# Attention's matrix engine order: the probability matmuls of a step split into halves, one half ahead of the projections and one behind them

## The chip, the cores and the metric

The kernel runs on one NeuronCore of one Trainium2 chip. The metric is the device time of one execution in microseconds. Engine names: PE is TensorE (matmul), PEld its weight loads, DVE VectorE, ACT ScalarE, POOL GpSimd, SP SyncE, which issues most DMAs.

## The reference

The input is (4, 16, 512, 512) in float32. Layer 0 is a depthwise 3x3 convolution, then window attention (8x8 windows, 2 heads of 8 channels) with residual, then an MLP of 64 hidden channels with exact GELU and residual. Layers 1 to 3 are each two 3x3 convolutions of 16 channels with a ReLU between and a residual. The change touches the attention alone:

```
qkv = (win @ qkv_w.T + qkv_b)            # win: B_ windows x 64 tokens x 16 channels
q, k, v = (qkv[0] * hd ** (-0.5), qkv[1], qkv[2])
attn = jax.nn.softmax(jnp.einsum('bhnd,bhmd->bhnm', q, k), axis=-1)
out = jnp.einsum('bhnm,bhmd->bhnd', attn, v)
x = shortcut + (out @ proj_w.T + proj_b)
```

## The kernel before

The program runs stage after stage: borders, the depthwise convolution, attention, MLP, three residual layers. Attention works on 128 units (`UNITS`), each a stack of 8 image row blocks by 128 columns, that is 16 windows across by 8 blocks. The units are software-pipelined: in the step loop for unit `u`, PE makes q, k and v of `u` and `u-1`, the scores of `u-1` whose maximum is wanted, the transposed scores of `u-2` whose exponent is wanted, and the weighting by the probabilities of `u-2` (its last quarter with `u-3`). The first 6 units (`UN`) and the last ones are written out; between them a hardware loop runs 20 rounds of 6 units each. Each engine has its own instruction stream; only semaphores tie them together, so the order in which PE does its work is exactly the order written in `step`.

A unit has 8 steps (`STEPS`), i = 0 to 7. In every step PE issues, in this order:

- `score_t` (line 604, 16 matmuls, tile 98x64) and `score` (line 588, 8 matmuls, tile 32x128). The first waits for the exponent of the step before (ACT, line 708), the second for the maximum of the step before (DVE, line 777).
- the matmuls that carry few instructions or that wait for other engines: `qk_job` in steps 0 to 3 (lines 531, 532, 535: three matmuls of 512 columns), `turn` in 0 and 4 (557), `v_job` in 4 and 5 (549, 12 matmuls), `spread_inv` in 2 and 6 (569, 16 matmuls, which wait for DVE's reciprocals of the sums, line 788).
- in even steps `weigh` (line 624, probabilities times v), in odd steps `add_up` (line 636, the sums of the probabilities): 32 float32 matmuls in the program, 64 records in the trace, on tiles of 128 rows by 32 columns, spread over the four column groups.
- in steps 3 and 7 `project` (575, two records of 512 columns).

`weigh` ends with `pv_done`, on which ACT's copy `o_out` (721) waits; `add_up` ends with `sums_done`, on which DVE's `invert` (784 to 788) waits. `qk_job` j waits for `qk_low` of j-1: ACT copies the high half (688), DVE makes the low half (762) and two masked copies (767), then j+1 may overwrite the PSUM bank. `spread_inv` is late if `invert` is.

Of the kernel before, what the change touches and what calls it, by code (L numbers as in the profile page):

```python
# [87 lines left out]
def within(t, first, end):  # L88

    return not isinstance(t, int) or first <= t < end  # L90
# [174 lines left out]
SB = P // C  # L265
# [6 lines left out]
UNITS = IMAGES * BPI // SB * UPS  # L272
HALF = 512
HALVES = 2
# [9 lines left out]
UN = 6  # L284
STEPS = WIN // 2
# [68 lines left out]
def attention(nc, w_d, wqkv, bqkv, x, z):  # L354
# [4 lines left out]
    with ExitStack() as ctx:  # L359
# [34 lines left out]
        v_done, v_ready, t_done, probs_ready = (sem(n) for n in ("v_done", "v_ready", "t_done", "probs_ready"))  # L394
        pv_done, sums_done, inv_ready, spread_done = (sem(n) for n in ("pv_done", "sums_done", "inv_ready", "spread_done"))
        inv_whole, inv_high, o_ready, att_ready = (sem(n) for n in ("inv_whole", "inv_high", "o_ready", "att_ready"))
# [7 lines left out]
        has_c = lambda u: within(u, 2, UNITS + 2)  # L404
        has_rest = lambda u: within(u, 3, UNITS + 3)
# [113 lines left out]
        def _(pe):  # L519
            pe.wait_ge(prepared, 1 + 2 * HEADS)  # L520

            def qk_job(u, c, j):
                which, half = (1, 1, 0, 0)[j], j % 2
                if j == 0:
                    pe.wait_ge(x_high, u + 1)
                    if has_s(u) and within(u, 2, UNITS):
                        pe.wait_ge(v_ready, 2 * (u - 1))
                else:
                    pe.wait_ge(qk_low, 4 * u + j)
                tokens = slice(half * HALF, (half + 1) * HALF)  # L530
                nc.tensor.matmul(misc[0][:, :], wqkv[:, 0, which, :], xh[c % 2][:, 0, tokens], start=True, stop=False)
                nc.tensor.matmul(misc[0][:, :], wqkv[:, 1, which, :], xh[c % 2][:, 0, tokens], start=False, stop=False)
                if j == 0:
                    pe.wait_ge(x_low, u + 1)
                nc.tensor.matmul(misc[0][:, :], wqkv[:, 0, which, :], xh[c % 2][:, 1, tokens], start=False, stop=True).then_inc(qk_done, 1)
# [17 lines left out]
            def turn(count, half):  # L553
                pe.wait_ge(max_ready, STEPS // 2 * count)
                if not isinstance(count, int) or count > 3:
                    pe.wait_ge(z_ready, count - 3)
                nc.tensor.matmul(misc[1][0:HEADS * PAIRS * WPH, 0:P], top[half][:, :, :].rearrange("q k w -> q (k w)"),
                                 eye16[:, :], start=True, stop=True).then_inc(turned, 1)
# [14 lines left out]
            def project(count):  # L573
                pe.wait_ge(att_ready, count)
                nc.tensor.matmul(misc[1][:, :], proj[:, :], att[:, :], start=True, stop=True).then_inc(projected, 1)

            def score(u, c, i):
                b, half = (c - 1) % 2, i // 4
                if i == 0:
                    pe.wait_ge(masked, 4 * u)  # L580
                if i > 0 or within(u, 2, UNITS + 1):
                    pe.wait_ge(max_ready, STEPS * (u - 1) + i)
                for j in range(4):
                    w = 4 * (i // 2 % 2) + j
                    for bank in range(2):
                        p = 2 * (i % 2) + bank
                        rows = slice(2 * C * p, 2 * C * (p + 1))
                        last = nc.tensor.matmul(scores[:, bank, j * P:(j + 1) * P],  # L588
                                                sided[b][rows, half, w, :, :].rearrange("k a n -> k (a n)"),
                                                headed[b][rows, half, w, :, :].rearrange("k h m -> k (h m)"), start=True, stop=True)  # L590
                last.then_inc(s_done, 1)

            def score_t(u, c, k, i):
                s, half = (c - 2) % 2, i // 4
                if i % 4 == 0:
                    pe.wait_ge(stack_in[half][s], 16 * STACK_LOADS * (floor(c, k, -2, 2) + 1))
                    pe.wait_ge(rows_in[half], 64 * (u - 1))
                if i > 0 or within(u, 3, UNITS + 2):
                    pe.wait_ge(probs_ready, STEPS * (u - 2) + i)
                for j in range(2):  # L600
                    w = (2 * i + j) % WPH
                    for p in range(PAIRS):
                        for h in range(HEADS):
                            last = nc.tensor.matmul(scores_t[h * TOK:(h + 1) * TOK, j, p * P:(p + 1) * P],  # L604
                                                    ks[s][:, h, half, p, w, :], qs[s][:, :, half, p, w, :],
                                                    start=True, stop=True)
                last.then_inc(t_done, 1)

            block_of = lambda quad, t: probs[(2 * quad + t // 2) % NPROBS][:, t % 2, :]

            def weigh(v, c, quad):

                second = quad % 2
                pe.wait_ge(probs_ready, STEPS * v + 2 * quad + 2)
                if quad == 0:
                    pe.wait_ge(v_ready, 2 * v + 2)
                if second == 0 and (quad > 0 or within(v, 1, UNITS)):
                    pe.wait_ge(o_ready, HALVES * v + quad // 2)
                for t in range(4):
                    at = (4 * second + t) * TOK  # L620
                    for side in range(2):
                        for p in range(PAIRS):
                            g = 2 * p + side
                            last = nc.tensor.matmul(weighted[2 * C * p:2 * C * (p + 1), at:at + TOK],  # L624
                                                    vt[c % 2][:, 4 * quad + t, 2 * C * g - C * side:2 * C * (g + 1) - C * side],
                                                    block_of(quad, t)[:, g * TOK:(g + 1) * TOK], start=(side == 0), stop=(side == 1))
                last.then_inc(pv_done, 1)

            def add_up(v, quad):

                second = quad % 2
                if second == 0 and (quad > 0 or within(v, 1, UNITS)):
                    pe.wait_ge(inv_whole, HALVES * v + quad // 2)
                for g in range(SB):
                    for t in range(4):
                        last = nc.tensor.matmul(sums[2 * C * t:2 * C * (t + 1), 0:TOK], marks[:, second, g, :],  # L636
                                                block_of(quad, t)[:, g * TOK:(g + 1) * TOK],
                                                start=(second == 0 and g == 0), stop=(second == 1 and g == SB - 1))
                last.then_inc(sums_done, 1)

            def step(u, c, k):
                for i in range(STEPS):
                    if has_c(u):
                        score_t(u, c, k, i)
                    if has_s(u):
                        score(u, c, i)
                    if i < 4 and has_x(u):
                        qk_job(u, c, i)
                    if i == 0 and has_c(u):
                        turn(HALVES * (u - 1), 1)  # L650
                    if i == 2 and has_rest(u):
                        spread_inv(HALVES * (u - 2), HALVES * (u - 1) if has_c(u) else None)
                    if i == 4 and has_s(u):
                        turn(HALVES * (u - 1) + 1, 0)
                    if i in (4, 5) and has_s(u):
                        v_job(u, c, i - 4)
                    if i == 6 and has_c(u):
                        spread_inv(HALVES * (u - 2) + 1, HALVES * (u - 1) + 1 if has_s(u) else None)
                    if i == 0 and has_rest(u):
                        weigh(u - 3, (c - 3) % UN, 3)  # L660
                    if i == 1 and has_rest(u):
                        add_up(u - 3, 3)
                    if i in (2, 4, 6) and has_c(u):
                        weigh(u - 2, (c - 2) % UN, i // 2 - 1)
                    if i in (3, 5, 7) and has_c(u):
                        add_up(u - 2, i // 2 - 1)
                    if i == 3 and has_rest(u):
                        project(HALVES * (u - 2))
                    if i == 7 and has_c(u):
                        project(HALVES * (u - 2) + 1)  # L670
            run(pe, step)

        @block.scalar
# [770 lines left out]
```

## Time and profile before

| | us |
|---|---|
| median of 3 runs | 8471.33 (8462.7 to 8475.82) |
| the profiled execution | 8498.01, its span 8496.3 |
| attention within the span | some 866 to 4505, 128 units |
| mean granted TensorE clock | 0.964 |

Times in a row are microseconds from the start of the span unless marked ns. "Idle before" is the idle time of an engine ahead of a group of instructions and what ended it; "issue" means that nothing the profile shows was waited for. A timeline row that ends in no bracket followed its predecessor on that engine without a gap.

### The profile page before, as it was taken

What the parts mean: (1) busy time and instruction counts of PE and PEld (TensorE: products, weight loads), DVE (VectorE), ACT (ScalarE), POOL (GpSimd) and SP (SyncE); (2) the same over time, 40 slices, a digit from 0 to 9 for tenths busy, and PEclk for the clock granted to TensorE, in tenths of its full rate; (3) what the DMA queues carried; (4) which work ended last, traced back from release to release, by engine and by line L of the source; (5) the groups of instructions that cost most, each with busy time, mean ns of one, the idle gap of its engine ahead of it and who ended that gap; (6) DMA issues with size and microseconds to landing.
All of it is one profiled execution on the core that took longest, in us unless ns stands there. A gap on an engine that the chain in (4) does not pass through costs nothing. (4 is left out here: it accounts for less than half of the span.)

```text
span 8496.3 us, 312301 instructions
## 1 busy us (share of the span) xinstructions
PE 7542.2 (89%) x134642; PEld 3836.1 (45%) x134642; DVE 4493.8 (53%) x5241; ACT 4439.8 (52%) x4967; POOL 1522.9 (18%) x2467
## 2 busy tenths in 40 slices
PE   5996888888888888888888999799989999888886
PEld 2442666666666666666663222233333333223232
DVE  2444766666666666666663333355545555344343
ACT  3553555555555555555555666444434444455554
POOL 1434111011111111111012444200000000122222
PEclk9997999999999999999999999999999999999998
DMA  9996444444444444444444666544444554466665
GB/s 262 275 283 171 143 134 132 132 134 133 135 134 132 131 132 132 135 133 132 130 133 120 156 156 155 136 154 155 157 144 144 156 155 157 139 178 182 173 178 155
DMA packets 1115583, 1318.45 MB, mean 155 GB/s; under 512 B 180176, under 2 KB 915152, under 8 KB 1098096
## 3 DMA queue, kind: packets, MB, share of 16 engines
q1 hardware_dynamic: 942064, 881.98, 37.4%
q0 software_dynamic: 135552, 402.80, 14.9%
q10 hardware_dynamic: 36864, 16.79, 0.9%
q8 instruction: 957, 15.68, 0.8%
q14 instruction: 146, 1.20, 0.0%
HBM read 688.88 MB, written 557.06 MB: 147 GB/s over the span
## 5 line engine op out<-in xcount | busy, mean ns | idle before, releaser
L708 ACT ACTIVATE at_probs<-at_ps_t 128x1024 f32<-128x1024 f32 x1024 | 1049.5, 1025 | 1405.0 <-PE at_ps_t L604 1403.5
L777 DVE TENSOR_REDUCE at_top<-at_ps_s 128x16 bf16<-128x1024 f32 x1024 | 1258.5, 1229 | 708.9 <-PE at_ps_s L588 697.3
L1044 PE MATMUL layer_ps<-layer_x_parts,layer_taps 128*128 128x512 f16 x4644 | 1179.6, 397 | 256.8 <-DVE layer_x_parts L1261 234.7
L1044 PE MATMUL layer_ps<-layer_h_parts,layer_taps 128*128 128x512 f16 x4644 | 1115.5, 381 | 12.4 <-DVE layer_y L1281 12.4
L1267 DVE TENSOR_TENSOR layer_h_parts<-layer_hidden,layer_h_parts 128x2048 f16<-128x2048 f32 (+1 forms) x195 | 443.8, 2276 | 950.4 <-ACT layer_h_parts L1232 950.4
L1220 ACT ACTIVATE layer_hidden<-layer_ps,layer_bias 128x2048 f32<-128x2048 f32 (+1 forms) x195 | 383.0, 1964 | 965.0 <-PE layer_ps L1044 965.0
L1044 PEld LDWEIGHTS layer_ps<-layer_x_parts,layer_taps 128*128 128x128 f16 x4644 | 425.1, 99 | 961.5 <-issue 342.6
L604 PE MATMUL at_ps_t<-at_qs,at_ks 98*64 98x128 f16 x16384 | 683.5, 226 | 102.6 <-issue 101.9
L1261 DVE TENSOR_TENSOR layer_x_parts<-layer_x,layer_x_parts 128x2176 f16<-128x2176 f32 (+1 forms) x195 | 468.5, 2402 | 578.4 <-ACT layer_x_parts L1212 578.3
L636 PE MATMUL at_ps_sums<-at_probs,at_sum_marks 128*32 128x64 f32 x32768 | 640.0, 223 | 116.0 <-issue 114.2
L935 ACT ACTIVATE mlp_hid<-mlp_ps,b 128x1024 f32<-128x1024 f32 x512 | 569.5, 1113 | 293.7 <-PE mlp_ps L907 293.3
L1044 PEld LDWEIGHTS layer_ps<-layer_h_parts,layer_taps 128*128 128x128 f16 x4644 | 414.3, 96 | 658.1 <-issue 187.9
L604 PEld LDWEIGHTS at_ps_t<-at_qs,at_ks 98*64 98x64 f16 x16384 | 506.8, 112 | 383.6 <-issue 313.7
L636 PEld LDWEIGHTS at_ps_sums<-at_probs,at_sum_marks 128*32 128x32 f32 x32768 | 520.3, 111 | 291.0 <-issue 262.8
L624 PE MATMUL at_ps_o<-at_probs,at_v 128*32 128x64 f32 x32768 | 608.4, 225 | 39.4 <-issue 38.3
L907 PE MATMUL mlp_ps<-mlp_z,w 32*128 32x512 f32 x2048 | 576.3, 643 | 56.7 <-DVE mlp_y L946 46.6
L946 DVE SCALAR_TENSOR_TENSOR mlp_y<-mlp_ps,by,mlp_z 128x512 f32<-128x512 f32 x256 | 287.6, 1124 | 584.0 <-PE mlp_ps L900 583.9
L68 PE MATMUL pos_ps<-pos_x_parts,pos_taps_parts 128*128 128x512 f16 x2304 | 511.6, 380 | 90.7 <-DVE pos_x_parts L214 90.6
L624 PEld LDWEIGHTS at_ps_o<-at_probs,at_v 128*32 128x32 f32 x32768 | 509.4, 112 | 91.5 <-issue 54.2
L1243 ACT COPY layer_rows<-layer_turned 128x2048 f32<-128x2048 f32 x65 | 264.8, 4074 | 523.2 <-issue 513.1
L1281 DVE SCALAR_TENSOR_TENSOR layer_y<-layer_ps,layer_bias,layer_x 128x1024 f32<-128x1024 f32 (+1 forms) x390 | 479.3, 1271 | 77.8 <-PE layer_ps L1044 77.8
L588 PE MATMUL at_ps_s<-at_headed,at_sided 32*128 32x128 f16 x8192 | 427.3, 221 | 82.6 <-issue 78.1
(106 smaller groups left out, 9513.0 us busy)
## 6 DMA issues: line engine op xcount, KB each, us to landing
layer_x<-y SPq DMA_DIRECT2D x128, 1088.0 KB, 6.4
qk_scratch<-at_qk SPq DMA_DIRECT2D x256, 512.0 KB, 3.1
y<-layer_y POOLq DMA_DIRECT2D x248, 512.0 KB, 7.6
at_ks<-qk_scratch SPq DMA_DIRECT2D x3072, 32.0 KB
at_qs<-qk_scratch SPq DMA_DIRECT2D x1536, 64.0 KB
pos_x<-in_x SPq DMA_DIRECT2D x512, 128.0 KB, 9.1
y<-pos_y POOLq DMA_DIRECT2D x512, 128.0 KB, 6.9
at_x<-y SPq DMA_DIRECT2D x128, 512.0 KB, 4.6
```

What stands on the lines that cost most here:

```text
L68: nc.tensor.matmul(out[n][:, :], taps[:, wpart, tap, :], x[:, n, part, tap:tap + W], start=(tap == 0 and wpart == part == 0), stop=False)
L604: last = nc.tensor.matmul(scores_t[h * TOK:(h + 1) * TOK, j, p * P:(p + 1) * P], ks[s][:, h, half, p, w, :], qs[s][:, :, half, p, w, :], s ...
L624: last = nc.tensor.matmul(weighted[2 * C * p:2 * C * (p + 1), at:at + TOK], vt[c % 2][:, 4 * quad + t, 2 * C * g - C * side:2 * C * (g + 1 ...
L636: last = nc.tensor.matmul(sums[2 * C * t:2 * C * (t + 1), 0:TOK], marks[:, second, g, :], block_of(quad, t)[:, g * TOK:(g + 1) * TOK], sta ...
L708: nc.scalar.activation(probs[i % NPROBS][:, :, :], scores_t[:, :, :], ACT.Exp).then_inc(probs_ready, 1)
L777: nc.vector.tensor_reduce(top[half][:, :, w:w + 4].rearrange("q (h p) w -> q p w h", h=HEADS)[:, p:p + 2], scores[:, :, :].rearrange("q b ...
L907: last = nc.tensor.matmul(wide[:, r, p, :], w1[rows, p, :], zt[s][rows, r, :], start=True, stop=True)
L935: nc.scalar.activation(hid[r][:, 2 * half:2 * half + 2, :], wide[:, r, 2 * half:2 * half + 2, :], ACT.Gelu, bias=b1[:, 0:1]).then_inc(hid_ ...
L1044: last = nc.tensor.matmul(out[:, t, :], taps[:, wpart, t // 2, shift, :], src[:, bank_slots(t, shift), part, 2:2 + QW], start=(shift == 0 ...
L1261: nc.vector.tensor_tensor(x_parts[s % 2][:, 0:n, 1, 2:2 + QW], xt[s][:, 0:n, :], x_parts[s % 2][:, 0:n, 0, 2:2 + QW], ALU.subtract).then_i ...
L1267: nc.vector.tensor_tensor(h_parts[gs][:, 1:1 + n, 1, 2:2 + QW], hidden[gs % 2][:, 0:n, :], h_parts[gs][:, 1:1 + n, 0, 2:2 + QW], ALU.subtract)
L1281: last = nc.vector.scalar_tensor_tensor(slots_of(yt[gs % 2], n)[:, e], in_banks(ps2, n)[:, e], bias[:, 1:2], slots_of(xt[gs], n)[:, e], AL ...
```

## The change

`weigh` and `add_up` take a new argument `part`. Part 0 holds the waits and the first half of the matmuls (two of four windows of a weighting, four of eight groups of the sums), part 1 the second half and the semaphore increment. `step` calls part 0 right behind `score`, ahead of `qk_job`, `turn`, `spread_inv` and `v_job`, and part 1 where the whole stood. No matmul is added or taken away. In step 7 nothing stands between the two halves, so its order is what it was.

```
-            def weigh(v, c, quad):
+            def weigh(v, c, quad, part):
...
-                for t in range(4):
+                for t in (2 * part, 2 * part + 1):
...
-                last.then_inc(pv_done, 1)
-
-            def add_up(v, quad):
+                if part == 1:
+                    last.then_inc(pv_done, 1)
+
+            def add_up(v, quad, part):
...
-                for g in range(SB):
+                for g in range(part * SB // 2, (part + 1) * SB // 2):
...
+            def weighed(u, c, i, part):
+
+                if i == 0 and has_rest(u):
+                    weigh(u - 3, (c - 3) % UN, 3, part)
+                if i == 1 and has_rest(u):
+                    add_up(u - 3, 3, part)
+                if i in (2, 4, 6) and has_c(u):
+                    weigh(u - 2, (c - 2) % UN, i // 2 - 1, part)
+                if i in (3, 5, 7) and has_c(u):
+                    add_up(u - 2, i // 2 - 1, part)
...
                     if has_s(u):
                         score(u, c, i)
+                    weighed(u, c, i, 0)
                     if i < 4 and has_x(u):
                         qk_job(u, c, i)
...
-                    if i == 0 and has_rest(u):
-                        weigh(u - 3, (c - 3) % UN, 3)
-                    if i == 1 and has_rest(u):
-                        add_up(u - 3, 3)
-                    if i in (2, 4, 6) and has_c(u):
-                        weigh(u - 2, (c - 2) % UN, i // 2 - 1)
-                    if i in (3, 5, 7) and has_c(u):
-                        add_up(u - 2, i // 2 - 1)
+                    weighed(u, c, i, 1)
```

## Rows read from the trace of the kernel before

**Rows 1.** Windows: attention, the stages behind it, and one round of the loop (columns in the first row).
```profile
core 0: us, PE busy (x) PEld busy (x) DVE busy (x) ACT busy (x) POOL busy (x), PEclk, DMA share, GB/s
866.00:4505.00 3639.00, 3215.07 (x99202) 2288.67 (x99199) 2422.22 (x3798) 2035.63 (x3174) 374.01 (x252) 0.97 0.43 132
4505.00:8496.30 3991.30, 3626.25 (x32174) 1233.58 (x32173) 1712.57 (x1252) 1998.97 (x1384) 850.77 (x1680) 0.96 0.55 156
...
2165.33:2335.98 170.65, 150.22 (x4682) 106.64 (x4675) 114.73 (x181) 96.19 (x151) 17.85 (x12) 0.98 0.44 134
```

**Rows 2.** Waits of PE in 1000 to 4000: total us, times, longest.
```profile
PE at_ps_sums L636 <- issue: 93.0, 148, 1.8
PE at_ps_t L604 <- issue: 84.9, 57, 3.1
PE at_ps_s L588 <- issue: 68.5, 53, 2.2
PE at_ps_m L569 <- DVE at_inv_parts L788: 48.1, 136, 0.5
PE at_ps_o L624 <- issue: 31.0, 67, 1.5
PE at_ps_m L535 <- POOL at_x_parts L506: 9.7, 28, 0.4
```

**Rows 3.** Timeline of PE, end of step 1 and step 2 of one unit.
```profile
2178.68 0.64 PE L604 MATMUL at_ps_t<-at_qs,at_ks 98*64 98x128 f16 x16
2179.25 0.40 PE L588 MATMUL at_ps_s<-at_headed,at_sided 32*128 32x128 f16 x8
2179.58 0.39 PE L531 MATMUL at_ps_m<-at_x_parts,wqkv 128*128 128x512 f16 x1
...
2180.76 0.64 PE L569 MATMUL at_ps_m<-at_inv_parts,at_spread 128*128 128x64 f16 x16 [0.36 <-DVE at_inv_parts L788]
2181.33 1.10 PE L624 MATMUL at_ps_o<-at_probs,at_v 128*32 128x64 f32 x64
2182.36 0.64 PE L604 MATMUL at_ps_t<-at_qs,at_ks 98*64 98x128 f16 x16
```

**Rows 4.** DMA queues over the round of rows 1: packets, MB, share of 16 engines.
```profile
q8 instruction: 39, 0.64, 1.7%
```

**Rows 5.** Timeline of PE: stalls inside a group.
```profile
2110.02 0.34 PE L588 MATMUL at_ps_s<-at_headed,at_sided 32*128 32x128 f16 x6 [1.34 <-issue]
...
2123.86 0.27 PE L604 MATMUL at_ps_t<-at_qs,at_ks 98*64 98x128 f16 x3 [1.61 <-issue]
```

**Rows 6.** Timeline of PE behind a loop branch, step 0.
```profile
2169.74 0.64 PE L604 MATMUL at_ps_t<-at_qs,at_ks 98*64 98x128 f16 x16 [3.06 <-issue]
...
2171.03 0.63 PE L532 MATMUL at_ps_m<-at_x_parts,wqkv 128*128 128x512 f16 x1
2171.45 0.63 PE L535 MATMUL at_ps_m<-at_x_parts,wqkv 128*128 128x512 f16 x1
2172.70 0.31 PE L557 MATMUL at_ps_m<-at_eye,at_top 128*64 128x128 bf16 x1 [0.62 <-DVE at_top L777]
```

**Rows 7.** Windows behind another loop branch: granted clock is the column behind POOL.
```profile
2000.00:2006.80 6.80, 5.68 (x102) 3.43 (x95) 2.83 (x5) 3.39 (x5) 0.00 (x0) 0.50 0.30 83
```

**Rows 8.** Timeline, steps 5 and 6: what releases line 569.
```profile
2021.72 0.56 DVE L784 RECIPROCAL at_inv<-at_ps_sums 128x64 f32<-128x64 f32 x1 [0.80 <-PE at_ps_sums L636]
2022.55 0.22 DVE L788 TENSOR_TENSOR at_inv_parts<-at_inv,at_inv_parts 128x64 f16<-128x64 f32 x1
```

**Rows 9.** Timeline, steps 1 and 2: the chain behind `qk_job` 1, in DVE's order.
```profile
2008.16 0.75 DVE L762 SCALAR_TENSOR_TENSOR at_qk<-at_ps_m,bqkv,at_qk 128x512 f16<-128x512 f32 x1 [0.45 <-ACT at_qk L688]
2010.16 0.23 DVE L788 TENSOR_TENSOR at_inv_parts<-at_inv,at_inv_parts 128x64 f16<-128x64 f32 x1
2010.30 1.22 DVE L777 TENSOR_REDUCE at_top<-at_ps_s 128x16 bf16<-128x1024 f32 x1
2012.64 0.40 PE L588 MATMUL at_ps_s<-at_headed,at_sided 32*128 32x128 f16 x8
```

More of the change, by code:

```diff
@@ L609, in _ @@
             block_of = lambda quad, t: probs[(2 * quad + t // 2) % NPROBS][:, t % 2, :]
-            def weigh(v, c, quad):
+            def weigh(v, c, quad, part):
                 second = quad % 2
[L614 to L618, printed above, removed]
-                for t in range(4):
+                if part == 0:
+                    pe.wait_ge(probs_ready, STEPS * v + 2 * quad + 2)
+                    if quad == 0:
+                        pe.wait_ge(v_ready, 2 * v + 2)
+                    if second == 0 and (quad > 0 or within(v, 1, UNITS)):
+                        pe.wait_ge(o_ready, HALVES * v + quad // 2)
+                for t in (2 * part, 2 * part + 1):
                     at = (4 * second + t) * TOK
@@ L626, in weigh @@
                                                     block_of(quad, t)[:, g * TOK:(g + 1) * TOK], start=(side == 0), stop=(side == 1))
-                last.then_inc(pv_done, 1)
-            def add_up(v, quad):
+                if part == 1:
+                    last.then_inc(pv_done, 1)
+            def add_up(v, quad, part):
                 second = quad % 2
-                if second == 0 and (quad > 0 or within(v, 1, UNITS)):
+                if part == 0 and second == 0 and (quad > 0 or within(v, 1, UNITS)):
                     pe.wait_ge(inv_whole, HALVES * v + quad // 2)
-                for g in range(SB):
+                for g in range(part * SB // 2, (part + 1) * SB // 2):
                     for t in range(4):
@@ L638, in add_up @@
                                                 start=(second == 0 and g == 0), stop=(second == 1 and g == SB - 1))
-                last.then_inc(sums_done, 1)
+                if part == 1:
+                    last.then_inc(sums_done, 1)
+            def weighed(u, c, i, part):
[7 more added lines that the diff above has]
+                    add_up(u - 2, i // 2 - 1, part)
             def step(u, c, k):
```

## The prediction

> **What bounds the kernel now.** I read the windows first, since the change touches attention alone: its 3639 us hold 128 units, 28.4 us each; the 3991 us behind it run other code and stay as they are [rows 1]. PE is busy 88% of the stretch, DVE 67%, ACT 56%. So the next question is what PE's idle time is, and the waits of PE answer it [rows 2]. In 3000 us, which is 105 units, the lines 636, 604, 588 and 624 lose 277.4 us to "issue", in 325 stalls; true waits for another engine are small: 48.1 us at line 569 for DVE's reciprocals, 9.7 us at line 535 for POOL.
>
> What "issue" is shows in the timeline. The stalls stand in the middle of a group, behind two of eight `score` matmuls or thirteen of sixteen `score_t` matmuls, where the program has no wait [rows 5]. The same round of the loop has 39 packets on the instruction queue for 4682 matmuls and 4675 weight loads [rows 1, 4], so one packet brings about 240 instructions, and 325 stalls in 3000 us stand against 39 x 3000 / 170.65 = 686 packets: PE waits for every second packet of its own program. It reads instructions as fast as they come only where they are slow to execute. A weighting is 128 instructions in 1.03 us, `qk_job` 6 instructions in 0.8 us. The reader is to see two consequences: PE's order is the bound, so a microsecond added on PE counts, but what is added inside a packet whose end is waited for is swallowed. I put that at one half, 325 in 686.
>
> The third loss is the loop's branch, once per 6 units: 3.06 us before the first `score_t` and 0.62 us more before `turn`, at the next packet [rows 6]. [...]
>
> **The change part by part.**
>
> *Switches of tile shape.* This is the term that decides. Look at the starts in the timeline of one step [rows 3]. The 64 records of line 624 begin at 2181.33, and as the last one ends 1.10 us later and lasts 0.22 us it starts at 2182.21; inside the group the spacing is 0.88 / 63 = 0.014 us. The next group, of another tile shape, starts at 2182.36, 0.15 us behind the last. `score` to `qk_job` is the same: last start 2179.25 + 0.40 - 0.22 = 2179.43, next at 2179.58, 0.15 us. A change of tile shape costs 0.13 us over the spacing inside a group. Before, each step goes from `score` (32x128) to full-array matmuls and from these to 128x32. After, it goes from `score` to 128x32 (the same 0.15 us), from 128x32 to the full array (new), and back as before. That is one more switch in steps 0 to 6, none in step 7: 7 x 0.13 = 0.93 us per unit, 119 us over 128 units. [...] I take 0.13, because both pairs in the rows show it.
>
> [...]
>
> *The wait at line 569 in step 6.* DVE inverts as soon as the sums of step 5 are there, and is done at 2022.77 [rows 8]; nothing of this moves, as the second half of `add_up` stays last in its step. But `spread_inv` now comes behind half a weighting, 0.5 us later, more than its longest wait of 0.5 us [rows 2]. Of the 136 waits most are of this kind; read off the timeline of 112 units, step 6 has 0.28 us per unit. Gain 36 us.
>
> *The same wait in step 2* is another one. There DVE's order is low half of `qk_job` 1 (2008.16), then the reciprocals (end 2010.39) [rows 9]. `qk_job` 1 moves back by the same half in step 1, so the reciprocals move with it. Only the two switches ahead (in step 1 and in step 2) take something off it; 0.08 of its 0.18 us per unit, 10 us.
>
> *The wait for POOL at line 535*, step 0: 9.7 us in 105 units. Half a weighting covers its longest, 0.4 us. Gain 12 us.
>
> *What else moves back by half a group.* `qk_job` to ACT to DVE to the next `qk_job` is a ring whose members all move; no wait there. The maximum of step 2 starts behind the reciprocals at 2010.30, ends at 2011.52, and is wanted by `score` at 2012.64 [rows 9]; with 0.65 us of delay 0.5 us of slack stays. `turn` feeds ACT's copy and four small DMAs of SP, wanted four steps later. `v_job` comes later in 4 and 5; both of ACT's copies move with it and its exponents behind them, which PE wants one step (3 us) later. Part 0's own waits are for things that `score_t` of the same step has waited for, or older. All this I cost at nothing; the cover is the step itself, and if it were gone `score_t` would wait for line 708.
>
> *Behind the branch.* Before, PE does `score_t`, `score` and the whole `qk_job` while the second packet comes, and stalls at `turn` [rows 6]. The stall shows where the first packet ends: behind `score_t`, `score` and `qk_job`, 54 matmuls and loads and some waits. After, the instructions behind `score` (48) are the 64 of the half weighting, so the packet's end falls into these, before `qk_job`, and the 3 x 0.42 = 1.26 us of `qk_job` at the lower clock [rows 6] no longer lie beside the fetch. I take 1.0 us for 20 branches, 20 us (bounds 0 and 25), and do not halve it, since the next packet there is not waited for.
>
> **Sum.** Switches +119, waits -58, leaves +61; half of it swallowed by stalls, +30; the branch +20: **+50 us**. The rows are of an execution of 8498.01 us, span 8496.3; the sum makes 8548 of it. The runs' median is 8471.33, so I give 8471 + 50 = **8521 us**.
>
> **The rivals.**
>
> [...]
>
> 2. *Fewer waits for instructions*, the one that ends faster. A step's few-instruction matmuls now stand between two halves of 64 instructions instead of ahead of 128. If more packets than before hold such a slow piece between their order and their end, stalls go. For it: the big ones, 1.3 and 1.6 us [rows 5], stand a step behind where 176 instructions run without a pause. Against: the dense run between two slow pieces (half, 48, half) has the same 176 instructions. Five big stalls less per round are 5 x 1.3 x 21 = 137 us: 8384; three are 82 us: 8439. It decides from 50 + 17 = 67 us on, a fifth of the 336 us that the 277.4 make over the 3639 us of attention.
>
> 3. *Nothing is swallowed* because stalls move to other packets, and more windows fall to the lower clock: 61 + 25, and 20 further stretches of 3.4 us at half clock, 1.7 us each: +120, 8591.
>
> That the change does nothing is excluded: in seven of eight steps PE's order differs, and each engine executes in its order.
>
> **How the numbers follow.** Chances: forecast 0.52 (own range 8490 to 8550), rival 1 0.18, rival 2 0.18, rival 3 0.12. What a measurement can tell from no change is 0.2%, 17 us. Slower: 0.45 of the forecast, 0.12 of rival 3, 0.02 of rival 1, 0.59. Faster: 0.15 of rival 2, 0.04 of rival 1, 0.01 of the forecast, 0.20. Same: 0.21, the rest of the four. The range takes in rival 1, the mild end of rival 2 and most of rival 3: 8430 to 8590.
>
> **What would show it.** Right: in the timeline after, the full-array matmul behind the first half starts 0.15 us behind its last record; the wait at line 569 falls from 48.1 us to some 15, that at 535 to nothing; the "issue" waits of the four lines fall a little, to some 250 us in as many units; attention takes 28.8 us per unit; behind the branch, the stall stands inside the first half of `weigh`, before `qk_job`. Wrong: a spacing near 0.02 us at the new switch (rival 1); "issue" under 200 us (rival 2); a new wait of `score` or `score_t` for lines 777 or 708, which would break the claim that the chains have slack.

## The result and the profile after

The changed kernel takes 8349.99 us, the median of 4 runs (8335.23 to 8351.25), against 8471.22 us (8462.7 to 8475.82) for the kernel before on the same chip: a ratio of 0.9854, 95% interval 0.9837 to 0.9871. That is 121 us less, where 50 us more were forecast, and it lies below the range. The profiled execution took 8349.99 us, its span 8348.3, against 8498.01 and 8496.3 before: 148 us less. The profiled execution before was 27 us longer than its median, so the profiles differ by more than the medians do.

The windows of the changed kernel, attention, one round of the loop and the stages behind (columns as in [rows 1]):

```profile
856.30:4355.10 3498.80, 3266.44 (x99243) 2297.80 (x99243) 2400.77 (x3803) 2045.87 (x3178) 376.13 (x253) 0.98 0.45 138
2107.71:2274.27 166.56, 153.02 (x4683) 107.46 (x4676) 113.71 (x181) 96.52 (x152) 17.90 (x12) 0.98 0.45 138
4355.10:8348.30 3993.20, 3627.04 (x32196) 1234.40 (x32188) 1713.25 (x1253) 1999.73 (x1384) 850.77 (x1680) 0.96 0.55 156
```

The stages behind attention take 3993 us as before (3991). All of the difference is in attention: from the first to the last of its matmuls on PE it is 3542 us instead of 3688, 146 less. There PE is *busier*, 3266 us instead of 3215, for the same matmuls. So PE has more to do and finishes sooner; the time came out of its idle time, which the waits of PE in 1000 to 4000 show (columns as in [rows 2]):

```profile
PE at_ps_t L604 <- issue: 60.0, 37, 3.3
PE at_ps_o L625 <- issue: 52.7, 60, 2.0
PE at_ps_m L569 <- DVE at_inv_parts L796: 28.5, 92, 0.3
PE at_ps_s L588 <- issue: 27.3, 30, 2.0
PE at_ps_sums L638 <- issue: 25.3, 46, 1.4
```

The four lines lose 165.3 us to "issue" in 173 stalls; before it was 277.4 in 325 [rows 2], in 105 units instead of 109. Line 569 waits less, line 535 no longer waits for POOL.

The timeline of PE after, the same place as [rows 3]:

```profile
1956.27 0.40 PE L588 MATMUL at_ps_s<-at_headed,at_sided 32*128 32x128 f16 x8
1956.60 0.65 PE L625 MATMUL at_ps_o<-at_probs,at_v 128*32 128x64 f32 x32
1957.18 0.39 PE L531 MATMUL at_ps_m<-at_x_parts,wqkv 128*128 128x512 f16 x1
...
1958.32 0.63 PE L569 MATMUL at_ps_m<-at_inv_parts,at_spread 128*128 128x64 f16 x16 [0.31 <-DVE at_inv_parts L796]
1958.88 0.65 PE L625 MATMUL at_ps_o<-at_probs,at_v 128*32 128x64 f32 x32
```

The half of 32 records starts at 1956.60; its last one, 0.22 us long, starts at 1957.03, and `qk_job` at 1957.18: the new switch costs 0.15 us, as forecast. Over 112 units the median from the first half to `qk_job` is 151.6 ns in 200 cases.

PE behind a loop branch, as [rows 6]:

```profile
2111.90 0.64 PE L604 MATMUL at_ps_t<-at_qs,at_ks 98*64 98x128 f16 x16 [2.84 <-issue]
...
2115.14 1.07 PE L625 MATMUL at_ps_o<-at_probs,at_v 128*32 128x64 f32 x29 [2.04 <-issue]
```

The second stall now stands behind three records of the half weighting, as forecast.

**An account per unit.** To add these up I divided the distance from each PE start to the next, over 112 units in the middle, into five parts: the usual distance for that pair of instructions at full clock ("matmuls", which holds the switches), what is above it where no semaphore is waited for ("stalls"), real waits for another engine, what the lower clock adds, and the two stalls at the branch. Figures worked out from the trace, us per unit:

```
                  total  matmuls  stalls  waits  clock  branch
before            28.74   23.57    3.22    .67    .78    .48
after             27.60   24.53    1.53    .43    .64    .49
after less before -1.14   +0.96   -1.69   -.24   -.14   +.01
forecast          +0.39   +0.93   -0.24   -.45   .00    +.16
```

The parts miss each total by 0.02, by rounding and method. The measured sum, 1.14 us by 128 units, is 146 us, the difference of the two profiles in attention. The forecast's -0.24 is what its half came to: (119 - 58) / 2 = 30.5 us over 128 units. One term is off by 1.45 us per unit, 186 us in all: the stalls. The others are off by 0.03 to 0.21. This is rival 2.

### The profile page after: what moved, and what is told of

Read it like the earlier page. It is cut to its first block and busy times, and to the rows that moved or that the text cites. A ratio compares the mean times of both kernels' runs of the same rounds, so it can differ in the third digit from the quotient of the medians.

```text
span 8348.3 us, 312301 instructions
## 1 busy us (share of the span) xinstructions
PE 7586.8 (91%) x134642; PEld 3842.8 (46%) x134642; DVE 4466.2 (53%) x5241; ACT 4443.5 (53%) x4967; POOL 1523.4 (18%) x2467
## 5 line engine op out<-in xcount | busy, mean ns | idle before, releaser
L625 PE MATMUL at_ps_o<-at_probs,at_v 128*32 128x64 f32 x32768 | 712.8, 226 | 60.2 <-issue 59.5
L638 PE MATMUL at_ps_sums<-at_probs,at_sum_marks 128*32 128x64 f32 x32768 | 678.8, 223 | 32.5 <-issue 29.6
L625 PEld LDWEIGHTS at_ps_o<-at_probs,at_v 128*32 128x32 f32 x32768 | 531.8, 112 | 164.3 <-issue 76.2
L696 ACT ACTIVATE at_qk<-at_ps_m,bqkv 128x512 f16<-128x512 f32 x512 | 351.8, 687 | 427.7 <-PE at_ps_m L535 427.7
L770 DVE SCALAR_TENSOR_TENSOR at_qk<-at_ps_m,bqkv,at_qk 128x512 f16<-128x512 f32 x512 | 383.3, 749 | 303.2 <-ACT at_qk L696 303.0
```

## The experiments

All times are medians; the ratio to the kernel before on the same chip at the same time is that of the means of all runs, so it can differ by 0.1% from the ratio of two medians. The runs stand in four groups; before took 8456.81 us in the first (`b_shift128`, `a_shift128`, `whole_first`), 8442.57 in the second (`hold`, `halves_26`, `whole_not45`), 8503.74 in the third (`switches`, `halves_01345`, `halves_256`, `mixed`) and 8495.51 in the fourth (the rest). So ratios are compared, not times. "Per unit" is the account above, of the one profiled execution; between groups its totals differ by as much as before does, 61 us or 0.5 us per unit. Before itself was profiled only beside the result. The expectations name theories: A, luck of where the packets end; B, PE's waits hold back the request for the next packet (the author's guess, which `hold` tests); C, the mix of slow and fast instructions counts; C1 and C2 are explained where they stand.

**Is it luck of the packets' place?** The instruction queue carries packets of 16,384 bytes (all 957 of before, and all 957 of after), 39 a round in both kernels, as in [rows 4]. From one branch of the loop to the next the traces of both have 9,522 records of PE's instructions, in each of 19 rounds: matmuls, weight loads and those of its sequencer. Counted from the branch, the stalls stand at the same instruction number modulo 256 throughout a kernel, 78 to 80 in both: of the pauses over 1 us behind the first 256 records of a round, all 122 of before and all 44 of after stand at 78. So I take 256 instructions for one packet; 9,522 by 39 packets is 244. If the change had only moved slow pieces out of the packets' ends, another phase would undo it. 64 matmuls and their loads put ahead of attention's loop move all that follows by 128 instructions, half of that period. Added to before (`b_shift128`) and to after (`a_shift128`):

```
             pe.wait_ge(prepared, 1 + 2 * HEADS)
+            for _ in range(64):
+                nc.tensor.matmul(misc[1][:, 0:P], eye16[:, :], eye16[:, :], start=True, stop=True)
```

> The order of before, with 64 small matmuls (128 instructions, half a packet of instructions) ahead of attention's loop on TensorE, whose result is overwritten. Every packet then ends 128 instructions earlier in the loop. Theory A (the gain was luck of where the packets end): the stalls for instructions change a lot, from 3.3 us per unit to anything between 1.5 and 4, and the time with them, 8250 to 8560. Theory B (the order itself makes the requests earlier, because the waits of a step come behind more work): stalls stay at 3.0 to 3.6 us per unit, the time within 40 us of 8471.

> The order of after with the same 128 instructions ahead. Theory A: stalls go from 1.6 us per unit towards the mean of both kernels, 2.5, the time to 8450 or so. Theory B: 1.4 to 2.0 us per unit, the time within 40 us of 8350.

Measured: 8498.19 us, ratio 1.0046 (1.0029 to 1.0062), and 8341.42 us, 0.9849 (0.9827 to 0.9871). The stalls moved to numbers 205 and 206 in both (152 of 152 pauses over 1 us at 205 in `b_shift128`, 66 of 69 in `a_shift128`), to other lines, but their sum stayed: 3.03 and 1.53 us per unit, inside theory B's 3.0 to 3.6 and 1.4 to 2.0, where A had some 2.5 for `a_shift128`. The waits of PE in `b_shift128` show the move against [rows 2], line 604 up from 84.9, line 588 (here 590) down from 68.5:

```profile
PE at_ps_t L606 <- issue: 134.9, 81, 4.2
PE at_ps_sums L638 <- issue: 73.9, 105, 1.4
...
PE at_ps_s L590 <- issue: 25.0, 26, 2.1
```

So the gain is not luck of the place: at this other place it is even larger, 8341 against 8498 us. The place does cost something by itself, since `b_shift128` is 0.46% slower than before, clear of the noise. Only one other place was tried. What brings the gain is the order.

**Must the work be halved, or only brought forward?** In `whole_first` both parts stand right behind `score`, so there is no new switch and no finer alternation:

```
                     weighed(u, c, i, 0)
+                    weighed(u, c, i, 1)
...
-                    weighed(u, c, i, 1)
```

> Weighting and sums whole, both halves, ahead of the projections of their step. The tile shape then changes as often as before the change, 0.93 us per unit less than after it. Theory B (later waits): at least as few stalls as after, so 8350 less up to 119 us, 8230 to 8300, unless projections that start 0.5 us later still make a chain late. Theory C (what counts is that slow and dense instructions alternate more finely): the halves are undone, stalls go back to 3 us per unit, 8420 to 8480.

Measured: 8370.6 us, 0.9903 (0.9875 to 0.993), between the two forecasts, so neither theory had it right. Two thirds of the gain, but by another account: matmuls 23.31 us per unit, 1.22 less than after; stalls 2.53, 1.00 more. So bringing the weighting ahead of the small work helps without halving, and halving takes off a further microsecond of stalls and gives it back in switches. New waits come in, since all small work is late by a whole weighting (the profiled execution, 8357 us, was the fastest of the four):

```profile
PE at_ps_t L604 <- ACT at_probs L716: 30.7, 79, 0.4
```

That is the cover which the prediction named as the one to lose; half a weighting does not lose it (after has no such row), a whole one does.

**Do PE's waits delay its packets?** In after, the small matmuls' waits are reached half a group later, when more of them are fulfilled: in 1000 to 4000 line 569 waits 92 times instead of 136, line 535 not at all instead of 28 times. `hold` is after, with the waits of `qk_job`, `v_job` and the `spread_inv` of step 6 issued ahead of the first half; no matmul moves:

```
                         score(u, c, i)
+                    hold(u, c, i)
                     weighed(u, c, i, 0)
...
-                        spread_inv(HALVES * (u - 2) + 1, HALVES * (u - 1) + 1 if has_s(u) else None)
+                        spread_inv(HALVES * (u - 2) + 1, HALVES * (u - 1) + 1 if has_s(u) else None, False)
```

> The matmuls in the order of after, but the waits of the projections (steps 0 to 3), of the values (4, 5) and of the spread inverses in step 6 stand where they stood before the change: right behind the scores, ahead of the first half. [...] Theory C (only the mix of instructions matters): stalls stay at 1.6, the time rises by the wait of line 569 in step 6 and little else, 8350 to 8400.

Measured: 8417.18 us, 0.9975 (0.9964 to 0.9987); most of the gain is gone. But the stalls are as few as after's, 1.42 us per unit. What came is real waiting, 0.98 us per unit, now ahead of the half weighting:

```profile
PE at_ps_sums L629 <- issue: 65.5, 103, 1.7
PE at_ps_o L616 <- issue: 32.7, 98, 0.6
PE at_ps_o L616 <- DVE at_qk L781: 27.3, 101, 0.4
```

(The rows put a part of it down to "issue", 98 and 103 times in place of 60 and 46.) So the waits are not what makes the stalls: theory B is out. Theory C had the stalls right, but not the time (8350 to 8400) nor the size of the waits. After itself did not run in this group, but both its runs had 1.53 and 1.54. The run shows something else: half a group of cover ahead of the small matmuls is worth most of the change's ratio, 0.9975 against 0.9854. Why the same early waits cost so much less in before, where `spread_inv` waited 0.61 us per unit in all, no run shows.

**Which steps matter?** `halves_26` halves only steps 2 and 6, `whole_not45` brings the whole forward in steps 0 to 3 and 6 and leaves 4, 5, 7. The next three mix these, by step: f as before, h halves, w whole ahead. `halves_01345` is hhfhhhff, `halves_256` ffhffhhf, `mixed` wwhffhhf. The edit is of one kind:

```
-                    weighed(u, c, i, 0)
+                    if i in (2, 6):
+                        weighed(u, c, i, 0)
...
-                    weighed(u, c, i, 1)
+                    if i in (0, 1, 3, 4, 5, 7):
+                        weighed(u, c, i, 0)
+                    if i in (0, 1, 3, 4, 5, 7, 2, 6):
+                        weighed(u, c, i, 1)
```

> Halves only in steps 2 and 6, those of the spread inverses, the longest waits; everything else as before the change. Two switches of tile shape more per unit instead of seven, 0.27 us instead of 0.93. Theory B with most of the hold at these two waits: stalls fall by at least half of what the full change gave (3.3 to 2.4 us per unit or less), time 8350 to 8420. Theory C: a share of 2 in 7 of the gain, stalls 2.8, time 8430 to 8470.

> Weighting and sums whole ahead of the projections and spread inverses in steps 0 to 3 and 6, as in whole_first, but behind the values in steps 4 and 5, as before the change. whole_first had 0.45 us per unit less of matmul work than before and lost 0.3 us to ACT's exponents behind the values. Theory B: no such wait of line 604 for ACT, stalls 1.5 to 2.8 us per unit, time 8270 to 8350. Theory C: stalls 3 us, 8370 or more.

> Halves in steps 0, 1, 3, 4 and 5, not in 2 and 6. Halves in 2 and 6 alone took 0.92 us of stalls and 0.5 us of true waits per unit for 0.27 us of switches. If the two parts add up, this one has 0.67 us of switches more than before and 0.8 us of stalls less, no wait less: within 25 us of before. If the stalls fall by much more (1.5 us), the gain of the full change came from here as well and the parts overlap.

> Halves in steps 2, 5 and 6. One switch more than halves_26, 0.13 us per unit; in step 5 the sums stood whole behind the values and were followed by the dense run of step 6. Theory C: stalls 1.9 to 2.1 us per unit, time 10 to 30 us under halves_26. If the switch is not repaid: 10 us over it.

> Whole ahead in steps 0 and 1 (no switch more), halves in 2, 5 and 6, sparse first in 3 and 4. Matmul work 23.85 us per unit, as halves_26, with slow pieces spread about as evenly as in after. Theory C: stalls 1.7 to 2.0 us per unit, total 27.0 us per unit, 8250 to 8310 with before at 8450. A new true wait (of `turn` or `qk_job` for chains that start later) would show by name and take 0.3 us or more.

```
                us     ratio    95% interval       matmuls stalls waits  total
halves_26     8339.31  0.9878  0.9861 to 0.9894    23.84   2.30   .15   27.42
whole_not45   8472.71  1.0034  1.0021 to 1.0046    23.31   2.88  1.23   28.49
halves_01345  8490.41  0.9985  0.9975 to 0.9994    24.25   1.95  1.29   28.77
halves_256    8403.78  0.9889  0.9872 to 0.9905    23.98   2.64   .11   27.98
mixed         8475.31  0.9960  0.9946 to 0.9974    23.81   2.54   .93   28.56
```

Against the expectations: `halves_26` came out better than either theory had it, `whole_not45` had about the stalls of C (2.88) and a wait that nobody forecast, `halves_01345` the time but with fewer stalls and new waits. `halves_256` and `mixed` go against theory C: it gave them 1.9 to 2.1 and 1.7 to 2.0 us of stalls per unit and times under `halves_26`; they had 2.64 and 2.54, and neither ratio is better than that of `halves_26`.

Two steps alone give some three quarters of the gain (1.22% and, repeated, 1.13%, against 1.46% and 1.57%): they pay two of seven switches, and save waits (0.67 to 0.15) and stalls (3.22 to 2.30, and 2.73 in the repeat below). The other five steps alone save 1.27 us of stalls, lose 0.68 of it again to switches and 0.62 to waits, and end where before was. Where `qk_job` moves back and `spread_inv` doesn't, the reciprocals are late:

```profile
PE at_ps_m L569 <- DVE at_inv_parts L802: 100.0, 188, 0.8
```

(`halves_01345`; 48.1 before.) `mixed` has the same, 69.1 us. `whole_not45` loses at `turn` (line 557), which waits for DVE's `at_z`:

```profile
PE at_ps_m L557 <- DVE at_z L815: 98.6, 106, 0.9
```

So where `qk_job` moves back, `spread_inv` has to move back too, which the change does. The reverse does no harm: in `halves_26` only `spread_inv` moves back, and line 569 has no wait for DVE at all.

**Is added time swallowed?** The supply of instructions as the bound would mean that added PE time costs little. `switches` is before, with `score_t` cut in two around `score`: as many instructions, one more switch a step, 8 x 0.13 = 1.04 us per unit. `after_switches` is the same on after.

```
                     if has_c(u):
-                        score_t(u, c, k, i)
+                        score_t(u, c, k, i, 0)
                     if has_s(u):
                         score(u, c, i)
+                    if has_c(u):
+                        score_t(u, c, k, i, 1)
```

> The order of before, but `score` stands between the two halves of `score_t`: one more change of tile shape in each of the eight steps, some 1.0 us of matmul work per unit, as many as the full change added, and no slow piece stands anywhere else. It asks what added time alone does to the stalls for instructions. The rule of the prediction (half is swallowed): stalls from 3.2 to 2.7 us per unit, time +60 us. Theory C1 (added time is swallowed almost whole, the supply of instructions being the bound): stalls 2.4 or less, time within 25 us of before. Theory C2 (the finer alternation of slow and dense is what counts): stalls 2.8 or more, time +70 to +130 us.

> The changed kernel with `score` between the halves of `score_t` in every step: again eight more changes of tile shape, 1.1 us of matmul work per unit. On the order of before the same addition was swallowed whole, stalls for instructions 3.2 to 2.1 us per unit. Here 1.5 us are left to swallow. If what a unit takes is mainly the supply of its instructions, stalls fall to 0.6 or less and the time rises by 40 to 80 us against after_again. If the stalls of the changed kernel have another cause than those of before, nothing is swallowed: +130 us or more.

Measured: `switches` 8491.61 us, 0.9988 (0.9978 to 0.9997). The matmuls take 0.99 us per unit more, and the kernel is not slower but a tenth of a per cent faster: stalls went from 3.22 to 2.27. All of the added time was swallowed, where the prediction's rule said half; C1 is borne out. `after_switches`: 8400.05 us, 0.989 (0.9874 to 0.9907), against 0.9843 for after in the same group. Matmuls +0.99, stalls from 1.54 to 0.90: here 0.64 of 0.99 was swallowed. The time rose by 46 us over `after_again`, inside the 40 to 80 expected; the stalls did not fall to 0.6. (The 2.1 us that this expectation gives for `switches` is 2.27 in the account.) Waits of PE in `switches`, then in `after_switches`:

```profile
PE at_ps_sums L637 <- issue: 86.4, 116, 1.9
PE at_ps_t L604 <- issue: 69.5, 41, 3.1
...
PE at_ps_s L588 <- issue: 1.4, 2, 1.1
```
```profile
PE at_ps_t L604 <- issue: 61.6, 35, 3.1
PE at_ps_o L626 <- issue: 45.2, 53, 2.1
PE at_ps_sums L639 <- issue: 17.2, 41, 1.0
```

The stalls have left line 588, where before lost 68.5 us [rows 2]: it now stands between two halves of `score_t`.

**Repeats and one more subset.** `after_again` is after unchanged, `halves_26_again` is `halves_26`, `halves_01236` is hhhhffhf: after without the halves of steps 4 and 5.

> The changed kernel once more, on the chip of these runs: 0.985 of before, stalls 1.4 to 1.7 us per unit. It says how far a decomposition repeats: if its stalls differ by over 0.3 from the first profile, differences of that size between other kernels say nothing.

> Halves in steps 2 and 6 alone, on the same chip as after_again: two switches against seven. First time 0.988 of before, stalls 2.3 us per unit and no wait of line 569. Expected again 0.984 to 0.990, within 0.3% of after_again.

> Halves in steps 0 to 3 and 6, sparse first in 4 and 5. Five switches, matmul work 24.25 us per unit. If the stalls fall with the evenness of the packets, they are between those of halves_26 and after, 1.7 to 2.0; the sum is then 27.3 to 27.6 us per unit, within 0.3% of after. The wait at line 569 stays at 0.4 us, as in after.

Measured: `after_again` 8353.65 us, 0.9843 (0.9827 to 0.986), stalls 1.54 us per unit, as before in after (1.53). `halves_26_again` 8390.74 us, 0.9887 (0.9871 to 0.9904), stalls 2.73 against 2.30 in the first run, while the ratio is the same; it is 0.44% slower than `after_again`, where at most 0.3% was expected. Before differs by 53 us between these two groups, 0.41 us per unit: the chips differ in the stalls themselves, by 0.43 us in this order. The packets' transfers take 1.09 us in the one and 1.16 in the other. So stalls of different groups are not told apart below 0.4 us. `halves_01236` 8448.14 us, 0.995 (0.9933 to 0.9967), stalls 2.33, waits 0.53, total 28.37: worse than `halves_26` with fewer halved steps and than after with more. Here theory C missed a third time: it gave 1.7 to 2.0 us of stalls and a time within 0.3% of after, and it was 1.1% over. Once the others are halved, steps 4 and 5 take off another 0.8 us per unit of stalls for 0.28 of switches; `turn` and `v_job` are what stands in them. No version beats after; `a_shift128` is the same within its interval.

## Why the prediction was wrong

*Switches: right.* 0.15 us each at the new places, +0.96 us per unit against +0.93. Rival 1, a switch that costs nothing, is excluded: the spacing is 0.15 us at the switch against 0.014 inside a group. But the switches did not decide the time.

*Waits: right in direction, wrong in step 2.* Line 535 went to nothing, as forecast. Line 569 went from 48.1 to 28.5 us, not to 15: 0.61 to 0.43 us per unit, with the waits too short for the rows. In step 6 the wait is gone, as forecast: 89 waits, 29.4 us in the 3000 us before, none after. In step 2, where the reciprocals move with `qk_job` 1, it was to shrink and it grew, from 47 waits and 18.7 us to 92 and 28.5; the timeline above has one of them, 0.31 us.

*The branch: place right, price wrong.* The stall stands in the first half of `weigh`, but the two stalls together cost 0.49 us per unit against 0.48. The 20 us were not lost.

*"What is added inside a packet whose end is waited for is swallowed. I put that at one half": the step that failed*, together with the argument against rival 2, that the dense run has the same 176 instructions. The term stood at 0.24 us less per unit; it measured 1.69 less, and that is nearly all of the miss. Both arguments take the number of stalls as given and let an edit fill them. The trace says that the stalls themselves change. At 665 packet ends (19 rounds of the loop, 35 a round) PE was held over 0.05 us 439 times before and 285 times after. The records of the packets whose end clearly held PE, put beside those of PE in both kernels, show how long a packet takes:

```
                                              before   after
packets that clearly held PE, in 112 units     357      209
packet starts, us after the 80th instruction
  that PE has begun of the one before it       .77      .68
its transfer takes, us                        1.19     1.10
PE goes on after the transfer's end, us       1.39     1.39
```

From the 80th instruction on that is 3.35 us before and 3.17 after, the sum of the three times. By the period of the stalls, 256, PE has 256 - 80 = 176 instructions to run in it. A step has about 200 (9,522 records in 48 steps) and, without stalls, takes 3.2 us (28.74 - 3.22 by 8 steps), so 176 last 2.8 us on average (an estimate from these counts): less than the 3.35 and 3.17 us. The stalls in either kernel (439 and 285 at 665 ends) agree with this, and so does `switches`, where 0.99 us of added time took off 0.95 us of stalls. The share that is swallowed is not the share of late packets: it was all in `switches` and 0.65 in `after_switches`.

It does not say why after has fewer. After has the slow work in two pieces, `score_t` and `score` (48 instructions in 0.9 us) and the small matmuls, with a half of 64 instructions (0.58 us) on either side, where before had both pieces together and then 128. But the time that PE needs for the last 176 instructions ahead of a packet's end is the same on average, 2.70 us before and 2.71 after. One delay for all packets, anything from 2.8 to 3.35 us, laid over these times gives after only 0.1 us per unit less of stalls. The 80th instruction is also a fit, the place against which the starts scatter least (the middle half within some 0.5 us), and it does not set the start: 24% of the transfers start before PE has begun it in before and 39% in after.

What the traces show in its place is that the transfers start earlier against PE's own progress. Averages over the same 665 packets of each kernel; "own work" is PE's time from the start of a transfer to the end of the packet that PE is in, without the stall there:

```
                                       before halves_26 after after_again hold
own work, us                            2.28    2.38    2.63    2.62    2.80
transfer + 1.39, us                     2.56    2.49    2.49    2.55    2.47
instruction of its packet that PE has
  reached at the start, median           112     101      93      95      81
stalls at these ends, us per unit       3.09    2.16    1.33    1.40    1.10
the same by (transfer + 1.39) less own
  work, packet by packet, where positive 3.00   2.13    1.43    1.47    1.11
```

The last two lines agree within 0.10 us, so in these five the stalls follow from when a transfer starts. Its own length is a small part at most: `after_again` has nearly the transfers of before (2.55 and 2.56 us in the second line) and the stalls of after (1.40 and 1.33). Why the new order starts the transfers earlier is open. More time on PE does it too: in `switches` the median is instruction 96, where before has 112. In size, time added alone took off 0.95 us of stalls (`switches`), order without added time 0.69 (`whole_first`, 3.22 to 2.53); together that is about the 1.69, but each figure carries the 0.4 us between chips, and `whole_first` fits the last line worse than the others (2.58 for 2.05 measured). That it is the order, and neither the packets' place nor PE's waits, is what the shifted kernels and `hold` show.

*The account of rival 2* was right in kind (fewer stalls, from 67 us on it decides) and too small: it gave 82 to 137 us, the stalls lost 1.69 x 128 = 216 us. My 0.18 for it rested on the count of the dense run, 176 in both, which does not tell the two orders apart. *Rival 3* did not come: the lower clock took 0.64 us per unit where it had taken 0.78, and PE's pauses became fewer as well: 23 stretches of attention at a granted clock of 0.50, 164 us together, against 37 and 208 (the shortest 3.41 us in both).

## What to carry to other kernels

Where a matrix engine runs thousands of short matmuls and its idle time is "issue" in the middle of groups, look at the packets of its instructions: here PE stalled at one number modulo 256 (78 in all 122 pauses over 1 us of before), and 127 us of time added on PE cost nothing on before (0.9988 of the time) and 46 us on after. In such a kernel an edit of the order has to be priced by what it does to these stalls, not only by the time it adds, and that price was not found by reasoning here: putting half of the fast instructions between the slow pieces took off half of the stalls (3.22 to 1.53 us per unit), but the rule "the more evenly mixed, the fewer" gave wrong stalls or times for `halves_256`, `mixed` and `halves_01236`. So try the orders and measure. When matmuls that produce something move back, move back those that wait for it as well (without it line 569 waited 100.0 us in `halves_01345` instead of 48.1), and put half a group of independent work ahead of them: `hold` lost most of the gain, 1.2% of the time by the ratios, by issuing the waits without that cover, though no matmul moved.

## What the runs showed of the hardware that was not expected

- PE's stalls for instructions stand at one number modulo 256 through a whole kernel: 78 to 80 in before and after (all 122 and all 44 pauses over 1 us at 78), 205 and 206 with 128 instructions ahead (152 of 152 at 205 in `b_shift128`, 66 of 69 in `a_shift128`). The instruction queue's packets are of 16,384 bytes, 39 for the 9,522 records of a round, 244 records to one.
- In before PE goes on 1.39 us (standard deviation 0.10, 357 packets) after the transfer of the packet that held it has ended, longer than that transfer itself, 1.19 us. In after it is 1.39 us (209 packets) behind a transfer of 1.10.
- The transfer of the next packet does not start at a fixed instruction of PE: at the median the 112th of 256 before, the 93rd after, the 81st in `hold`. The more work of its own PE had left at the start (2.28, 2.63 and 2.80 us), the shorter were the stalls at these ends (3.09, 1.33 and 1.10 us per unit).
- The same order on two chips gave 2.30 and 2.73 us of stalls per unit (`halves_26`, `halves_26_again`), with transfers of 1.09 and 1.16 us; before differed by 53 us between these chips.
- 0.99 us per unit of added switches, 127 us in all, changed the time of before by a factor of 0.9988 (`switches`).
